# A chunked recurrence with 16 experts on eight cores: prologue, epilogue and the order of VectorE's group work rewritten

**Profile.** One profiled execution on the slowest core, in us unless ns is written; L12 is line 12 of the kernel. 1 busy time (PEld: TensorE's weight loads), 2 busy tenths in 40 slices (PEclk: granted clock), 3 DMA queues, 4 the chain that ended last, 5 costly groups with the idle time before them and its releaser, 6 DMA issues.

```text
span 289.3 us, 9450 instructions; the slowest of 8 cores (284.0 to 289.3 us)
## 1 busy us (share of the span) xinstructions
PE 272.6 (94%) x2839; PEld 263.0 (91%) x2839; DVE 241.6 (84%) x1087; ACT 153.2 (53%) x612; POOL 188.2 (65%) x456
## 2 busy tenths in 40 slices
PE   7898799999999999999999999999999999999970
PEld 7778799999999999999999999999999999999750
DVE  4755753889899989999999999998999697978884
ACT  0655434556665565656655566666555666654200
POOL 3112544477677877697759776786679776757473
PEclk9995755999999999999999999999999999999997
DMA  5999300000000000000000000000000000000000
GB/s 129 316 350 331 128 0 1 3 2 1 3 11 0 14 3 4 7 5 9 3 12 1 11 3 10 3 12 2 9 3 8 6 2 14 0 11 5 9 11 18
DMA packets 4369, 10.67 MB, mean 37 GB/s; under 512 B 864, under 2 KB 2912, under 8 KB 3424
## 3 DMA queue, kind: packets, MB, share of 16 engines
q1 hardware_dynamic: 4320, 10.07, 11.0%
HBM read 9.02 MB, written 1.05 MB: 35 GB/s over the span
## 4 chain that ended last, share of the span: by engine, by line
PE 80%; DVE 10%; issue 3%; DMA 2%; POOL 1%; SPq 1%; ACT 1%; POOLq 0%; DVEq 0%
PE e_bank L1219 24%; PE chain_bank L1185 9%; PE chain_bank L1199 6%; PE t_bank L1099 4%; PE factor_bank L1162 4%; PE power_bank L1148 4%; PE factor_bank L1156 4%; PE power_bank L1137 4%; PE chain_bank L1193 3%; PE eighth_bank L1170 3%; DMA x_all<-x_rows 2%; PE gram_bank L1125 2%; PE gram_bank L1128 2%; PE gram_bank L1126 2%; DVE stats L766 2%
## 5 line engine op out<-in xcount | busy, mean ns | idle before, releaser
L390 POOL TENSOR_TENSOR pair<-prod 128x256 f32<-128x256 f32 x62 | 45.4, 733 | 36.2 <-DVE prod L840 35.1
L1219 PE MATMUL e_bank<-w_hi,xt_lo 128*128 128x256 f16 x256 | 66.7, 274 | 0.0
L1219 PE MATMUL e_bank<-w_hi,xt_hi 128*128 128x256 f16 x256 | 63.7, 276 | 0.1
L1219 PE MATMUL e_bank<-w_lo,xt_hi 128*128 128x256 f16 x256 | 63.5, 273 | 0.0
L372 POOL TENSOR_TENSOR xt_lo<-xt,xt_hi 128x256 f16<-128x256 f32 x63 | 42.3, 671 | 29.9 <-ACT xt L549 17.7
L543 ACT ACTIVATE xt_hi<-t_bank 128x256 f16<-128x256 f32 x63 | 24.2, 384 | 53.5 <-PE t_bank L1099 53.4
L1185 PE MATMUL chain_bank<-state_vr,xt 128*128 128x80 f32 x256 | 43.9, 271 | 1.5 <-DVE state_vr L831 1.5
L840 DVE TENSOR_TENSOR prod<-e_bank,gate 128x512 f32<-128x512 f32 x64 | 43.4, 677 | 0.2 <-issue 0.2
L1185 PEld LDWEIGHTS chain_bank<-state_vr,xt 128*128 128x128 f32 x256 | 39.5, 200 | 2.8 <-DVE state_vr L831 2.6
L536 ACT ACTIVATE xs<-x_all,shift,root 128x256 f32<-128x256 f32 x64 | 38.0, 596 | 0.0
L1199 PE MATMUL chain_bank<-err,xs 128*128 128x32 f32 x252 | 37.2, 245 | 0.0
(11 more groups left out here) (128 smaller groups left out, 815.8 us busy)
## 6 DMA issues: line engine op xcount, KB each, us to landing
x_all<-x_rows SPq DMA_DIRECT2D x7, 1024.0 KB, 17.9
out_rows<-z_sum SPq DMA_DIRECT2D x15, 64.0 KB, 1.7
x_all<-x_rows SPq DMA_DIRECT2D x2, 256.0 KB, 3.8
x_all<-x_rows SPq DMA_DIRECT2D x1, 512.0 KB, 7.2
w_raw<-experts SPq DMA_DIRECT2D x1, 512.0 KB, 7.9
state_raw<-state_t SPq DMA_DIRECT2D x1, 80.0 KB, 5.3
out_rows<-z_sum SPq DMA_DIRECT2D x2, 32.0 KB, 1.5
bias_eta<-bias SPq DMA_DIRECT2D x1, 24.5 KB, 4.3
```

The source lines that it names most:

```text
L390: nc.gpsimd.tensor_tensor(pair[:, j % 3].rearrange("p e c -> p (e c)"), prod[:, j % 3, 0:half].rearrange("p e c -> p (e c)"), prod[:, j % ...
L1219: ins = nc.tensor.matmul(bank[:, own, :], x, w[:, own, :], start=(piece == 0), stop=(piece == PIECES - 1), skip_group_check=True)
```

**Timings so far.**

| | value |
|---|---|
| time, median of 3 runs | 289.54 us |
| profiled execution, its own time | 291.08 us |
| its span (slowest core, core 4), granted clock | 289.3 us, 0.952 |
| core 0 | 284.2 us, 0.974 |
| core 3 | 286.9 us, 0.962 |
| core 5 | 284.8 us, 0.981 |
| core 7 | 287.6 us, 0.963 |
| PE busy | 272.6 us, 94% |
| DVE busy | 241.6 us, 84% |
| POOL busy | 188.2 us, 65% |
| ACT busy | 153.2 us, 53% |
| chain that ended last | PE 80%, DVE 10%, issue 3%, DMA 2% |

**Computes.**

```python
xn = layernorm(x)                                  # x: (8, 1024, 256)
v = xn @ Wkv[D:].T + bkv[D:]
def step(W, (xt, vt)):                             # scanned over the 1024 steps
    y = xt @ W.T
    return W - eta * 2 / (b * d) * ((y - vt).T @ xt), y
s = scan(step, W0, (xn, v))
probs = softmax(xn @ router_w.T + router_b)        # 16 experts
top_p, top_i = top_k(probs, 6); top_p /= sum(top_p)
f = sum_e (xn @ expert_w[e]) * gate[:, e] / acc    # gate from top_p, top_i
out = x + s * silu(f)
```

**Patch.** The loop starts at iteration 3 in place of 2, so chunks 0 to 2 stand ahead of it. The layernorm groups become (0, 2), (2, 4), (4, 8), (8, 12), (12, 16), then eights; three of them have their Newton steps on VectorE. State and bias are loaded behind the third part of x. Before the loop and in its first iterations `fill` stands in far more places, with 256 columns in place of 128; `keep_warm` stands in fewer. The experts run 2 pieces ahead in place of 4. VectorE's choice, sums, gates and silu of a group come behind `update`; the scale that is taken off the gates is applied by GpSimd after VectorE has formed them, in place of before; two small operations of each layernorm group from the fourth on go to GpSimd. In the end, the chunks whose expert sums are halved twice on GpSimd are up to chunk 59 (56 before), chunks 62 and 63 are halved once there in place of being reduced whole by VectorE, and the last group's product and sum with x are VectorE's. ScalarE's prologue, which gets one more chunk, is left out of the diff here, and so are the prologues of VectorE and GpSimd.

```diff
-NORM_GROUPS = [(0, 2), (2, 8)] + [(n, n + 8) for n in range(8, CHUNKS, 8)]
+NORM_GROUPS = [(0, 2), (2, 4), (4, 8), (8, 12), (12, 16)] + [(n, n + 8) for n in range(16, CHUNKS, 8)]
 NEWTON_STEPS = 3
 EARLY_OPS = 3 * NEWTON_STEPS
-EARLY_NORMS = 2
+EARLY_NORMS = 3
...
-DIRECT = CHUNKS - 2
-QUARTERED = CHUNKS - 7
+QUARTERED = CHUNKS - 4
 SUM_ITER = [j + GATE_LAG + 1 for j in range(CHUNKS)]
 SILU_ITER = [SUM_ITER[j] + 1 for j in GROUP_END]
-FIRST_ITER = 2
+FIRST_ITER = 3
 LAST_ITER = CHUNKS - 1
 OUT_ITER = [n + 2 for n in SILU_ITER]
 
-STATS_ITER = [1 if j < 16 else j // GROUP * GROUP - 14 + j % GROUP // 2 for j in range(CHUNKS)]
+STATS_ITER = [{12: 2, 13: 2, 14: 3, 15: 3, 16: 5, 17: 5, 18: 6, 19: 6}.get(j, j // GROUP * GROUP - 14 + j % GROUP // 2)
+              for j in range(CHUNKS)]
...
-PIECES, AHEAD = 12, 4
+PIECES, AHEAD = 12, 2
...
-                if n == 1:
+                if n == 2:
                     sp.dma_start(bias_eta[:], bias_in.broadcast_to([P, VR + 1])).then_inc(small_loaded, 16)
                     sp.dma_start(state_raw[:], state_in).then_inc(small_loaded, 16)
-                if n == 2:
                     sp.dma_start(w_raw[:], expert_in).then_inc(w_loaded, 16)
             for g in range(GROUPS):
-                sp.wait_ge(out_ready, g + 1)
+                if g < G62:
+                    sp.wait_ge(out_ready, g + 1)
+                else:
+                    sp.wait_ge(last_out, 1)
                 sp.dma_start(out[:, of(g), :], result[:, of(g), :]).then_inc(stored, 16)
...
-                    pool.wait_ge(guess_step, GUESS * (n + 1))
+                    pool.wait_ge(mv_ready, NORM_GROUPS[n][1])
+                    nc.gpsimd.tensor_scalar(neg_half_v[:, c], mv[:, c, 1], LN_EPS, -0.5, ALU.add,
+                                            ALU.mult).then_inc(negatives, 1)
+                    nc.gpsimd.tensor_scalar(neg_mean[:, c], mv[:, c, 0], -1.0, None, ALU.mult).then_inc(negatives, 1)
+                    pool.wait_ge(guess_step, guess_count(n + 1))
...
-            def unscaled_choice(g):
-                pool.wait_ge(route[g % G_RING], ROUTE * (g // G_RING) + 1)
-                if g >= G_RING:
-                    pool.wait_ge(gate_ready, g - G_RING + 1)
-                nc.gpsimd.tensor_tensor(sel_u[:, g % G_RING, 0:size(g)], sel[:, g % G_RING, 0:size(g)],
+            def unscaled_gates(g):
+                pool.wait_ge(gate_formed, g + 1)
+                nc.gpsimd.tensor_tensor(gate[:, of(g), :], gate_raw[:, g % G_RING, 0:size(g)],
                                         unscale[:].unsqueeze(1).broadcast_to([P, size(g), EXPERTS]),
-                                        ALU.mult).then_inc(sel_scaled, 1)
+                                        ALU.mult).then_inc(gate_ready, 1)
...
+            before_silu(G52)
+            readout(G52)
             shift_logits(G62)
-            unscaled_choice(G60)
+            unscaled_gates(G60)
             pairs(CHUNKS - 7)
-            readout(G52)
-            unscaled_choice(G62)
-            before_silu(G52)
-            pairs(CHUNKS - 6)
-            readout(G56)
+            quarters(CHUNKS - 7)
             product(G52)
             output(G52)
+            pairs(CHUNKS - 6)
+            quarters(CHUNKS - 6)
+            unscaled_gates(G62)
+            readout(G56)
             pairs(CHUNKS - 5)
+            quarters(CHUNKS - 5)
             readout(G60)
+            pairs(CHUNKS - 4)
             readout(G62)
-            pairs(CHUNKS - 4)
             pairs(CHUNKS - 3)
             before_silu(G56)
+            pairs(CHUNKS - 2)
             product(G56)
             output(G56)
+            pairs(CHUNKS - 1)
             before_silu(G60)
             product(G60)
             output(G60)
-            product(G62)
-            output(G62)
...
-                if j == CHUNKS - 1:
+                if j <= FIRST_ITER + 1 or j == CHUNKS - 1:
...
                     dve.wait_ge(quartered, j + 1)
                     terms = quad[:, j % 3]
-                elif j < DIRECT:
+                else:
                     dve.wait_ge(paired, j + 1)
                     terms = pair[:, j % 3]
-                else:
-                    dve.wait_ge(gated, j + 1)
-                    terms = prod[:, j % 3]
                 nc.vector.tensor_reduce(z_sum[:, j, :], terms.rearrange("p e c -> p c e"), AX.X,
                                         ALU.add).then_inc(summed, 1)
...
             def gates(g):
                 r, n = g % G_RING, size(g)
                 dve.wait_ge(route[g % G_RING], ROUTE * (g // G_RING) + 5)
-                dve.wait_ge(sel_scaled, g + 1)
-                nc.vector.tensor_tensor(gate[:, of(g), :], sel_u[:, r, 0:n],
+                if g >= G_RING:
+                    dve.wait_ge(gate_ready, g - G_RING + 1)
+                nc.vector.tensor_tensor(gate_raw[:, r, 0:n], sel[:, r, 0:n],
                                         factor[:, r, 0:n].unsqueeze(2).broadcast_to([P, n, EXPERTS]),
-                                        ALU.mult).then_inc(gate_ready, 1)
+                                        ALU.mult).then_inc(gate_formed, 1)
...
+            def last_products():
+
+                r, n = G62 % G_RING, size(G62)
+                dve.wait_ge(silu_ready, G62 + 1)
+                dve.wait_ge(y_ready, G62 + 1)
+                dve.wait_ge(out_ready, G62 - G_RING + 1)
+                nc.vector.tensor_tensor(sg[:, r, 0:n], silu2[:, r, 0:n], y[:, r, 0:n], ALU.mult).then_inc(last_product, 1)
+                dve.wait_ge(last_product, 1)
+                nc.vector.tensor_tensor(result[:, of(G62), :], sg[:, r, 0:n], x_all[:, of(G62), 0:COLS],
+                                        ALU.add).then_inc(last_out, 1)
...
             for k in range(FIRST_ITER, LAST_ITER):
                 routed, finished = group_after(k, CHOSEN), [g for g in range(GROUPS) if SILU_ITER[g] + 1 == k]
                 fresh = [j for j in range(CHUNKS) if STATS_ITER[j] == k]
+                if k == FIRST_ITER:
+                    fourth_factor(k)
+                    residual(k)
                 if chunk(k + SQUARE):
                     masked_gram(k + SQUARE)
                 if chunk(k - 1 + SQUARE):
                     second_factor(k - 1 + SQUARE)
-                if chunk(k - 1 + PROD4):
+                if k > FIRST_ITER:
                     fourth_factor(k - 1 + PROD4)
-                residual(k)
+                    residual(k)
                 for g in group_after(k, MARKED):
                     mark(g)
-                for g in routed:
-                    choose(g)
                 if chunk(k - GATE_LAG):
                     gate_experts(k - GATE_LAG)
                 if chunk(k + PROD4):
                     third_factor(k + PROD4)
-                if k == 2:
+                if k == 3:
                     for m in range(7):
                         scale_op(m)
-                if k == 3:
+                if k == 4:
                     high_weights(0)
                     high_weights(1)
+                top_logits(k)
+                for j in fresh:
+                    statistics(j)
+                update(k)
+
+                for g in routed:
+                    choose(g)
+                    both_sums(g)
+                    denominator(g)
+                    guarded_divisor(g)
+                    gate_factor(g)
+                    gates(g)
                 for g in finished:
                     silu(g)
-                for g in routed:
-                    both_sums(g)
-                top_logits(k)
-                for g in routed:
-                    denominator(g)
-                for j in fresh:
-                    statistics(j)
-                for g in routed:
-                    guarded_divisor(g)
                 for j in fresh:
                     mean_and_variance(j)
-                for g in routed:
-                    gate_factor(g)
-                for j in fresh:
-                    if j + 1 == NORM_GROUPS[NORM_GROUP_OF[j]][1]:
-                        guesses(NORM_GROUP_OF[j])
-                update(k)
                 for g in group_after(k, MARKED):
                     for j in range(*GROUP_SPANS[g]):
                         replace(j)
@@ -1042,52 +1099,55 @@
                 if chunk(k - GATE_LAG - 1):
                     sum_experts(k - GATE_LAG - 1)
                 for g in routed:
-                    gates(g)
                     weights_total(g)
+                for j in fresh:
+                    if j + 1 == NORM_GROUPS[NORM_GROUP_OF[j]][1]:
+                        guesses(NORM_GROUP_OF[j])
...
             fourth_factor(CHUNKS - 1)
             choose(G60)
+            both_sums(G60)
+            residual(CHUNKS - 1)
+            denominator(G60)
+            top_logits(CHUNKS - 1)
+            guarded_divisor(G60)
+            mark(G62)
+            gate_factor(G60)
+            replace(CHUNKS - 2)
+            replace(CHUNKS - 1)
+            gates(G60)
```

(257 more changed lines are left out.)

31 lines of the change are left out of this document (14 added, 17 removed).

**After the run.** The kernel now needs 2.3% more time.

| | before | after |
|---|---|---|
| median | 290.0 us (4 runs, 288.63 to 290.8) | 296.56 us (4 runs, 295.71 to 297.14) |
| ratio after to before | | 1.0229, 95% interval 1.0178 to 1.028 |
| spans of the cores, profiled execution | 284.0 to 289.3 us | 292.0 to 294.5 us |
| granted clock of the cores | 0.952 to 0.981 | 0.986 to 0.996 |

The account below looks back on a forecast made before the run. TensorE was taken to bound the kernel from the first experts to the loop's end, and before that a chunk's chain at low clock. Beginning, steady part, end and fills: 289.5 - 8.5 - 1.5 - 1 + 1 = 279.5 us, range 273.5 to 286.5.

Parts of the forecast that it names:

- the group's work moves behind the update, so the 0.7 us of excess can shrink: Steady loop: VectorE's router work goes behind the state's update; 0.1 us for each of 14 groups, 1.5 us off in all.
- the work delays the next chunk's factors instead: Steady loop: VectorE is nearly full, so the moved router work makes the next chunk's factors later; no size of its own.
- The clock comes back much earlier: Beginning: the new prologue and fills everywhere bring the clock back from its lower level, 0.50 at 40 to 45 us.
- What the fills cost where nothing waited: Extra fills lying where nothing waited add 1 us to the time.
- Chunks 2 to 6 need about 15 us, 12 us less on core 4: Beginning: four chunks at 3.75 us in place of 27.0 us, part of the gain being core 4's own.
- The sum's own term, 8.5 us off the slowest core: Beginning: 8.5 us counted off, after later chunk starts and a wait for the experts' weights give some back.
- End: net 1 us off: End: two 1.00 us sums halve, GpSimd halves products, two hand-overs go, TensorE gets two more pieces; net 1 us off.
- The strongest way to the other side: Fills don't hold the clock and some 40 add 8 us to the chain: about 295 us; slower by over 1% given 0.05.

**Why the prediction was wrong.**

**The outcome.** I predicted 279.5 us (273.5 to 286.5), faster; the kernel takes 296.6 us beside 290.0 us, ratio 1.0229. The main cause is the new order of VectorE's loop, which made the stretch from chunk 7 to chunk 62 10.9 us longer (221.5 us, 210.6 before): the router work of a group stands between the state's update and the next chunk's second factor, for which TensorE waits. With the old order put back into the changed kernel it took 284.1 us beside 289.1 us (0.9813); with the new order alone in the kernel before it took 308.7 us (1.066); with only the router work ahead of the update again 284.6 us (0.9829).

**The step that failed: "the group's work moves behind the update, so the 0.7 us of excess can shrink", counted as 0.1 us for each of 14 groups, 1.5 us off (14 times 0.1 is 1.4).** The loop took 10.9 us more. I had read the excess off the distance of two updates, 4.45 us in place of 3.7, and took it for lost time. But the update could be late by 0.7 us at a small cost: TensorE uses the state 1.16 us behind the start of an update that is in time and 0.46 us behind that of a late one, and these two uses were 3.75 us apart all the same. Only the use behind them came 0.18 us late. The iteration behind the late update took 3.28 us, and the mean was 3.84 us. I named the other side of the trade ("the work delays the next chunk's factors instead") and gave it no price. The runs give it: TensorE tolerates 1.61 us between an update's start and the second factor's, and every tenth beyond is a tenth of the chunk's time. The changed kernel has 2.28 us there in a group's iteration, 0.67 us over, and 1.99 and 1.81 us with the guesses and the silu. Ahead of the update VectorE idled 0.73 us at the same time, waiting for the gradient: the work was taken from where there was room and put where there was little.

Moving two statistics (0.65 us, nothing to do with gates) behind the update as well cost 1.4% against the kernel with the router work ahead, so it is the place and not the kind of work. Of the changed loop's excess over 3.75 us, 2.41 us in eight chunks, 2.0 us follow from that tolerance of 1.61 us. The other 0.4 us came once in eight chunks, in the iteration behind a router iteration: GpSimd idled up to 3.30 us until VectorE formed the gates, its Newton steps then ran late, and its first factor, for which TensorE's line 1216 waited 0.25 us, with them. In all GpSimd waited 38.2 us for gates in the changed loop and 24.5 us in the kernel with only the router work ahead of the update again:

```profile
engine line waited for: us in total, times, longest us
POOL gate L430 <- DVE gate_raw L940: 38.2, 13, 3.3
```

```profile
POOL gate L430 <- DVE gate_raw L940: 24.5, 14, 2.2
```

That the iteration of 4.2 us is gone in the second of these kernels agrees with this; no run took GpSimd's wait away alone.

**"The clock comes back much earlier": right.** The spans' clock rose from 0.952 to 0.981 up to 0.986 to 0.996, and with the fills left out the updates of chunk 5 came 1.0 to 3.9 us later (earliest and latest core) and the kernel took 2.6 us more (299.1 us). In the profiled executions the update of chunk 7 comes on the slowest core at 60.3 us before, at 58.0 us with the change but no fills, and at 54.3 us with them, so there the fills carry the larger part of what the beginning won (on the median core it is 55.5, 54.6 and 53.1 us). What the fills cost where nothing waited, 1 us in the sum, no run separates.

**"Chunks 2 to 6 need about 15 us, 12 us less on core 4": too much.** From the state's use of chunk 2 to that of chunk 6 the slowest core took 27.0 us before and takes 20.7 us now (26.4 to 47.1 us), although the clock is full. Other work than TensorE's bounds much of the first iterations: the chain that ended last runs there through VectorE's guesses and high halves and through GpSimd's low halves of the weights (2.24 us at 42.9 us). In VectorE's timeline of that stretch the weights' scales, the guesses and the high halves of the weights lie between chunks:

```profile
35.52 0.30 DVE L776 TENSOR_SCALAR w_scale<-rpower 128x16 f32<-128x16 f32 x1
...
36.55 0.26 DVE L856 SCALAR_TENSOR_TENSOR state_vr<-chain_bank,neg_g,state_vr 128x64 f32<-128x64 f32 x1
...
37.00 0.71 DVE L800 TENSOR_SCALAR vare<-mv 128x4 f32<-128x4 f32 x1
37.75 0.97 DVE L806 TENSOR_SCALAR half_bits<-vare 128x4 int32<-128x4 int32 x1
...
40.45 1.28 DVE L784 TENSOR_TENSOR w_hi<-w_raw,w_scale 128x512 f16<-128x512 f32 x2
...
41.74 0.26 DVE L856 SCALAR_TENSOR_TENSOR state_vr<-chain_bank,neg_g,state_vr 128x64 f32<-128x64 f32 x1
```

From the update of chunk 2 to that of chunk 3 it took 6.89 us and to that of chunk 4 another 5.19 us. Two operations of the guesses on four numbers take 0.71 and 0.97 us here (line 800, line 806), while GpSimd multiplies the weights beside them for 2.05 us. How much of the shortfall is due to each of these, no run shows. The sum's own term, 8.5 us off the slowest core, was nearer: 6.0 us off. On the median core it was 2.4 us (update of chunk 7 at 55.5 and 53.1 us), as the clock of the other cores had fallen less before (0.962 to 0.981 against 0.952); the prediction had that point, at too small a share.

**"End: net 1 us off": it is 0.4 us on.** Halving the last products on GpSimd did shorten the last two sums to 0.59 us each, but the last one now waits for GpSimd:

```profile
287.69 0.68 DVE L865 TENSOR_TENSOR prod<-e_bank,gate 128x512 f32<-128x512 f32 x1
...
290.34 0.59 DVE L876 TENSOR_REDUCE z_sum<-pair 128x32 f32<-128x256 f32 x1 [1.28 <-POOL pair L404]
```

VectorE idles for 1.28 us ahead of the last sum, behind GpSimd's product, output and halving. Before, two whole sums of 1.00 us stood there and waited for nobody.

**"The strongest way to the other side"** was that the fills don't hold the clock, at 295 us. The time was nearly met and the reason was wrong: they do hold it.

**What to carry to other kernels.**

In a pipeline over several engines, two updates that stand far apart are a loss only where the next ones don't catch up; take the mean over a whole period before counting an excess as a price (here 0.2 us of 0.7 was lost for good). Before moving work in an engine's order, measure the room on both sides: how long that engine idles for its input, and how long its consumers can do without its next result. Here it was 0.73 us ahead of the update, and 1.61 us behind it of which 1.36 us were already used.

**What the runs showed of the hardware.**

- Operations of VectorE with two small inputs can take several times as long while GpSimd works beside them. The divisor (two small inputs in SBUF) took 626 ns in the kernel before and 163 ns where GpSimd waited for the gates; a silu on 128x128 took 752 ns before and 424 ns in the changed kernel. In the kernel before, the divisor of each of the 13 groups between 60 and 262 us starts 0.05 to 0.1 us behind the start of GpSimd's `xt_lo` and ends about 0.02 us behind its end, as if it had been held until then (rows below). The sums over `quad` (one input) took 340 to 377 ns in all of the changed kernel. The table of specifications in the Trainium skill's "GPSIMD Engine Reference", section "Specifications", says that the two engines share their interfaces to SBUF and contend where VectorE's instruction has two inputs in SBUF or runs in a two-port mode; the traces agree for two inputs; for one input and constants they show 0.97 us beside GpSimd's multiplication of the weights and 0.17 us seven microseconds earlier (line 806), and the rows do not tell in which mode it ran.

```profile
113.28 0.67 POOL L372 TENSOR_TENSOR xt_lo<-xt,xt_hi 128x256 f16<-128x256 f32 x1
113.34 0.63 DVE L897 SCALAR_TENSOR_TENSOR bound<-denom,sums 128x4 f32<-128x4 f32 x1
```

- So a hand-over that makes GpSimd idle can be a gain: with the scaling of the finished gates there as the only change, the ratio to the kernel before was 0.9927 (0.9886 to 0.9968), though GpSimd then waited 26.3 us for gates in the loop.
- A TensorE that the profile shows as busy may be one at the lower clock: 9.97 us of 10 at a granted 0.50 without fills, with 58 matmuls, against 7.29 us of 10 at 1.00 with them, with 77, the fills among these.
